# GpSimd's product with C of a tile's second unit behind the fifth unit's drive, softplus in PSUM, and three other changes

### Which function is being tuned?

```python
# layer 0, per pixel of the sequence; 256 channels d, 16 states n
u = silu(conv1d(x_in));  dt, B, C = split(u @ W_xproj.T)
delta = softplus(dt @ W_dt.T + b_dt)
h[d, n] = exp(delta[d] * A[d, n]) * h[d, n] + delta[d] * u[d] * B[n]
y[d] = sum_n h[d, n] * C[n] + u[d] * D[d]
out = (y * silu(z)) @ W_out.T
# layer 3
out = conv3x3(x) + ifft2(einsum("bcxy,kcxy->bkxy", fft2(x)[:16, :16], fft2(padded w)[:16, :16])).real
```

### What does the change do?

Five things change. (1) GpSimd's product of unit 1 moves one step down, behind the drive of unit 4, and TensorE's sums of units 1 and 2 come one step later. (2) Softplus writes in place in PSUM; two copies on ScalarE, a step later, bring delta to SBUF, and VectorE's product du of half 1 reads PSUM. (3) At the start the image loads no longer wait for the weights, preparing small constants moves behind the first group norm, the first tile's copies are signalled by quarter, and VectorE forms the drive of unit 0 of tile 0. (4) In layer 3 TensorE's transform yields the three row-shifted versions at once (96 columns for 32), ScalarE scales them, and VectorE and GpSimd make the left and right taps by one add and one subtract; all 36 tap products go to one bank. (5) The split of layer 3's weights moves in part into the last group norm.

```diff
@@ order of products and sums @@
+def read_by_pool(w):
+    k = w % UNITS
+    return unit(w - 1) if k == 2 else unit(w) if k in (3, 5) else None
...
 def due(q):
-    return q + 2 if on_pool(q) or held(q) else q + 1
+    if q % UNITS == 1:
+        return q + 3
+    return q + 2 if on_pool(q) or held(q) or q % UNITS == 2 else q + 1
...
@@ GpSimd, in step w, after the drive of unit w + 2 @@
-                q = unit(w)
-                if q is not None and on_pool(q):
+                q = read_by_pool(w)
+                if q is not None:
...
@@ ScalarE @@
             def steps_of_time(t):
                 act.preload_act_table_set(SOFTPLUS)
+                for h in range(HALVES):
+                    act.wait_ge(S["dt_ready"], HALVES * t + h + 1)
+                    act.activation(mid_ps[h][:, :], mid_ps[h][:, :], ACT.Softplus,
+                                   bias=dt_b[:, h:h + 1]).then_inc(S["sp_ready"], 1)
+                act.preload_act_table_set(LN_EXP)
+
+            def keep_delta(t, h):
...
+                act.wait_ge(S["sp_ready"], HALVES * t + h + 1)
+                act.activation(delta[:, h, :], mid_ps[h][:, :], ACT.Copy).then_inc(S["delta_ready"], 1)
...
@@ VectorE @@
-                if t is not None and d == 1:
-                    dve.wait_ge(S["delta_ready"], t + 1)
+                if t is not None and d == 0:
+                    dve.wait_ge(S["delta_ready"], HALVES * (t + 1))
+                    if t == 0:
+                        dve.tensor_tensor(du[:, 0, :], mid_ps[0][:, :], u[0][:, 0, :], ALU.mult).then_inc(S["du0_ready"], 1)
...
-                    dve.tensor_tensor(du[:, 1, :], delta[:, 1, :], u[t % U_BUFS][:, 1, :],
+                    dve.tensor_tensor(du[:, 1, :], mid_ps[1][:, :], u[t % U_BUFS][:, 1, :],
...
+                if q == 0:
+                    dve.wait_ge(b_in[0], spread_done)
+                    dve.wait_ge(du_first[d], 16)
+                    dve.tensor_tensor(chain[0][:, d, :], du_rep[0][:, d, :], b_sb[0], ALU.mult).then_inc(S["drive0_ready"], 1)
...
@@ layer 3, VectorE (GpSimd makes the taps of y = 2 in the same way) @@
+            def side_taps(y):
+                base = x_tap[:, 3 * y + 1, :]
...
                 for r in range(2):
+                    dve.tensor_tensor(x4[:, :, r, :], b4[:, :, 1 - r, :], s4[:, :, r, :], ALU.mult)
+                dve.tensor_tensor(x_tap[:, 3 * y, :], base, rot_cos, ALU.mult).then_inc(S["rot1_done"], 1)
+                dve.wait_ge(S["rot1_done"], y + 1)
+                dve.tensor_tensor(x_tap[:, 3 * y + 2, :], x_tap[:, 3 * y, :], cross, ALU.add).then_inc(S["xt_ready"], 1)
+                dve.wait_ge(S["xt_ready"], 2 * y + 1)
+                dve.tensor_tensor(x_tap[:, 3 * y, :], x_tap[:, 3 * y, :], cross, ALU.subtract).then_inc(S["xt_ready"], 1)
...
```

More of the change, by code:

```diff
@@ L50 @@
 BC_BANKS = 4
-WINS1, W2_AT, W3_AT, CONV_AT = 3, 6, 6, 5
+WINS1, W2_AT, W3_AT = 3, 6, 6
 TURN_LAG, DFT_LAG, TURNED_LAG, KEEP_LAG = 1, 2, 3, 4
@@ L131, in shape_tables @@
     fw = np.zeros((W, MODES, 2))
-    fw[:, :, 0], fw[:, :, 1] = np.cos(two_pi * np.outer(w, fr)), -np.sin(two_pi * np.outer(w, fr))
+    fw[:, :, 0], fw[:, :, 1] = np.cos(two_pi * np.outer(w + 1, fr)), -np.sin(two_pi * np.outer(w + 1, fr))
     cos_h, sin_h = np.cos(two_pi * np.outer(hh, fr)), np.sin(two_pi * np.outer(hh, fr))
[L134 to L139, removed]
+    fh = np.zeros((H, 2, 3, 2, MODES))
+    for ky in range(3):
+        c, s = (f(two_pi * np.outer(hh + ky, fr)) for f in (np.cos, np.sin))
+        fh[:, 0, ky] = np.stack([c, -s], 1)
+        fh[:, 1, ky] = np.stack([s, c], 1)
+    rot = np.zeros((2, MODES, 2, MODES))
+    for r in range(2):
+        rot[0, :, r, :] = np.cos(two_pi * fr)[:, None]
+        rot[1, :, r, :] = (1, -1)[r] * np.sin(two_pi * fr)[:, None]
     ta = np.zeros((4, 2, MODES, TILES, ROWS, 4, 2))
@@ L245, in build @@
         tab_b = take(T)
-        fw, fh, rot = take(2 * MODES), take(4 * MODES), take(4 * T)
+        fw, fh, rot = take(2 * MODES), take(12 * MODES), take(2 * T)
+        rot_cos, rot_sin = rot[:, 0:T], rot[:, T:2 * T]
         win = [take(6 * PADW).rearrange("p (r w) -> p r w", r=6) for _ in range(2)]
@@ L284, in build @@
             x_tap = prods[1]
+            middle = x_tap.rearrange("p (y x) (b f c) -> p x b y f c", x=3, b=4, f=4)[:, 1]
         v_parts += [sb(f"v_part{2 + k}", [C, SIZE], F32R)[:, :] for k in range(2)]
@@ L318, in build @@
         b_in, c_in = [sem(f"b_in{g}") for g in range(GROUPS)], {g: sem(f"c_in{g}") for g in c_sb}
+        delta_first, du_first = ([sem(f"{n}_first{d}") for d in range(QUADS)] for n in ("delta", "du"))
         stored = [sem(f"stored{p}") for p in range(2)]
@@ L346, in build, with replicated @@
         rep_done, spread_done = 16 * QUADS, 16 * STATES
+        def replicated(h, n):
+            return rep_done * (n - 1 if h == 0 else n)
         block = ctx.enter_context(nc.Block())
@@ L365, in replicate, with replicate_first @@
                     sp.dma_start(dst[h][:, d, :], part).then_inc(signal[h], 16)
+            def replicate_first():
+                sp.wait_ge(S["delta_ready"], HALVES)
+                for d in range(QUADS):
+                    part = delta[32 * d:32 * (d + 1), 0, :].unsqueeze(1).broadcast_to([32, STATES, T])
+                    sp.dma_start(delta_rep[0][:, d, :], part).then_inc(delta_first[d], 16)
+                    if d == 0:
+                        sp.wait_ge(S["du0_ready"], 1)
+                    part = du[32 * d:32 * (d + 1), 0, :].unsqueeze(1).broadcast_to([32, STATES, T])
+                    sp.dma_start(du_rep[0][:, d, :], part).then_inc(du_first[d], 16)
             def spread(dst, t, row, signal):
@@ L374, in _ @@
                     t = tile_at(w, f"b{g}")
-                    if t is not None:
+                    if g == 1 and w == AT["b0"]:
+                        spread(b_sb[1], 0, B_ROW + 1, b_in[1])
+                    if t is not None and (t or g != 1):
                         sp.wait_ge(S["dts_ready"], t + 1)
+                        if t == 1 and g == 0:
+                            sp.wait_ge(S["drive0_ready"], QUADS)
                         if t:
-                            sp.wait_ge(S["drive_ready"], UNITS * (t - 1) + GROUPS + g + 1)
+                            sp.wait_ge(S["drive_ready"], UNITS * (t - 1) + GROUPS + g)
                         spread(b_sb[g], t, B_ROW + g, b_in[g])
@@ L388, in _ @@
                     t = tile_at(w, f"rep{h}")
-                    if t is not None:
-                        sp.wait_ge(S["delta_ready"], t + 1)
+                    if t == 0 and h == 0:
+                        replicate_first()
+                    elif t is not None:
+                        sp.wait_ge(S["delta_ready"], HALVES * (t + 1))
                         if t:
@@ L439, in _ @@
             group_norm(0)
-            pe.wait_ge(S["prep_dve"], D_CONV + 2)
             pe.wait_ge(S["prep_pool"], 3)
@@ L484, in _ @@
                 q = unit(w)
-                if q is not None and not on_pool(q):
+                if q and not on_pool(q):
                     bcast_c(q)
-                for q in (w - 2, w - 1):
+                for q in (w - 3, w - 2, w - 1):
                     if unit(q) is not None and due(q) == w:
@@ L505, in _ @@
                     if t:
-                        pe.wait_ge(S["delta_ready"], t)
+                        pe.wait_ge(S["delta_ready"], HALVES * (t - 1) + 1)
+                    if t == 1:
+                        pe.wait_ge(S["du0_ready"], 1)
                     mm(mid_ps[0][:, :], center, g_tile).then_inc(S["cen_ready"], 1)
@@ L510, in _ @@
                     pe.wait_ge(S["sq_ready"], t + 1)
+                    if t:
+                        pe.wait_ge(S["du1_ready"], t)
                     if t >= 3:
@@ L529, in _ @@
                         mm(mid_ps[h][:, :], w_dt[:, h, :], dts[t % 2]).then_inc(S["dt_ready"], 1)
+                if w == AT["dt"] + 1:
+                    bcast_c(0)
             pe.wait_ge(S["kernels_in"], KERNELS_IN)
@@ L652, in _, with tap @@
             group_norm(3)
-            pe.wait_ge(S["grstd_ready"], 4)
+            pe.wait_ge(S["dftw_ready"], TILES)
+            pe.wait_ge(S["conv2_done"], 2 * TILES)
             pe.wait_ge(S["dftt_ready"], 16 * TILES)
[L656 to L659, removed]
+            for b in range(4):
+                for f in range(4):
+                    dst, fy = spec_ps[b][:, 96 * f:96 * (f + 1)], 4 * b + f
+                    mm(dst, dft_wt[:, 2 * fy, :], fh[:, 0:96], stop=False)
+                    m = mm(dst, dft_wt[:, 2 * fy + 1, :], fh[:, 96:192], start=False)
+                m.then_inc(S["spec_ps"], 1)
+            def tap(k, first=False, last=False):
+                for j in range(4):
+                    m = mm(o_ps[:, C * j:C * (j + 1)], x_tap[:, k, C * j:C * (j + 1)], w3[:, k, :],
+                           start=first and j == 0, stop=last and j == 3)
+                return m
+            pe.wait_ge(S["base_ready"], 5)
```

(132 more changed lines are left out.)

28 lines of the change are left out of this document (12 added, 16 removed), and 2 rows, old and new, of the table AT.

### What did one profiled run look like?

One profiled execution on the slowest core, in us unless ns is written; L12 is line 12 of the kernel. 1 busy time (PEld: TensorE's weight loads), 2 busy tenths in 40 slices (PEclk: granted clock), 3 DMA queues, 4 the chain that ended last, 5 costly groups with the idle time before them and its releaser, 6 DMA issues.

```text
span 2441.7 us, 23884 instructions; the slowest of 8 cores (2431.5 to 2441.7 us)
## 1 busy us (share of the span) xinstructions
PE 1808.1 (74%) x6962; PEld 815.0 (33%) x6962; DVE 2255.3 (92%) x2220; ACT 1372.7 (56%) x2259; POOL 2093.2 (86%) x684
## 2 busy tenths in 40 slices
PE   1676677767767767677776767777469899799888
PEld 0222222222222222222222222222125555598777
DVE  3399999999999999999999999999969999799888
ACT  0566667666666666666666666666533222365322
POOL 1499999999999999999999999999949899666356
PEclk9888888888888888888888888888689999899899
DMA  5577777667777756777766767776610000000001
GB/s 162 95 113 117 105 113 119 98 98 115 115 106 117 115 95 106 116 110 106 124 103 96 114 116 106 113 118 98 103 48 1 1 0 0 2 14 13 10 27 44
DMA packets 123250, 205.74 MB, mean 84 GB/s; under 512 B 23792, under 2 KB 28912, under 8 KB 121968
## 3 DMA queue, kind: packets, MB, share of 16 engines
q1 hardware_dynamic: 120288, 202.72, 50.2%
q10 hardware_dynamic: 2832, 1.49, 0.3%
HBM read 13.29 MB, written 4.19 MB: 7 GB/s over the span
## 4 chain that ended last, share of the span: by engine, by line
POOL 37%; issue 16%; PE 15%; DVE 14%; DMA 7%; ACT 6%; SPq 3%; ACTq 1%; POOLq 0%; DVEq 0%
POOL arena L1008 21%; PE bank L424 15%; DMA arena<-arena 6%; POOL arena L1018 6%; POOL over L1027 5%; SPq L365 3%; DVE arena L1171 3%; DVE arena L1179 3%; POOL over L1030 3%; DVE v_part L1306 3%; ACT bank L728 2%; POOL arena L998 2%; POOL over L1033 1%; ACT L733 1%; DVE arena L1316 1%
## 5 line engine op out<-in xcount | busy, mean ns | idle before, releaser
L1171 DVE TENSOR_TENSOR_SCAN arena<-bank,state,arena 128x512 f32<-128x512 f32 x1024 | 1225.7, 1262 | 30.4 <-issue 20.1
L1008 POOL TENSOR_TENSOR arena<-arena 128x2048 f32<-128x2048 f32 x256 | 1165.9, 4582 | 12.0 <-DMA arena<-arena 12.0
L728 ACT ACTIVATE bank<-arena,a_neg 128x512 f32<-128x512 f32 x1024 | 697.5, 687 | 526.3 <-DVE arena L1171 524.7
L424 PE MATMUL bank<-arena,w_early 128*128 128x512 f32 x960 | 536.6, 682 | 94.1 <-ACT arena L782 35.6
L424 PE MATMUL bank<-arena,sum_sel 128*32 128x512 f32 x2048 | 314.4, 702 | 312.2 <-DVE arena L1179 307.1
L1018 POOL TENSOR_TENSOR arena<-arena 128x2048 f32<-128x2048 f32 x96 | 433.6, 4516 | 65.8 <-ACT state L717 65.8
L424 PE MATMUL bank<-arena,w_c 128*128 128x512 f32 x704 | 387.6, 685 | 94.2 <-DVE arena L1187 92.3
L1179 DVE TENSOR_TENSOR arena<-arena,bank 128x2048 f32<-128x2048 f32 x160 | 362.5, 2266 | 15.5 <-PE bank L424 15.2
L424 PEld LDWEIGHTS bank<-arena,w_early 128*128 128x128 f32 x960 | 192.0, 216 | 446.8 <-issue 376.9
L424 PEld LDWEIGHTS bank<-arena,w_c 128*128 128x128 f32 x704 | 151.6, 220 | 297.6 <-issue 156.7
L424 PE MATMUL bank<-v_part,w_hl 128*128 128x256 f32 x1728 | 228.1, 292 | 21.2 <-DVE v_part L1306 19.1
(11 more groups left out here) (135 smaller groups left out, 1890.2 us busy)
## 6 DMA issues: line engine op xcount, KB each, us to landing
arena<-arena SPq DMA_DIRECT2D x512, 256.0 KB, 4.8
arena<-arena SPq DMA_DIRECT2D x768, 64.0 KB, 4.0
xres<-in_x SPq DMA_DIRECT2D x8, 1024.0 KB, 12.3
out<-arena SPq DMA_DIRECT2D x16, 256.0 KB, 2.0
arena<-over SPq DMA_DIRECT2D x32, 64.0 KB
arena<-in_w SPq DMA_DIRECT2D x2, 576.0 KB, 5.3
arena<-in_t_rot SPq DMA_DIRECT2D x1, 1024.0 KB, 6.0
arena<-in_conv_rows ACTq DMA_DIRECT2D x1, 512.0 KB
```

The lines of the kernel that those rows point to most:

```text
L424: return pe.matmul(dst, lhs, rhs, start=start, stop=stop)
L728: act.activation(da_ps[i % DA_BANKS][:, :], delta_rep[h][:, d, :], ACT.Exp, scale=a_neg[:, QUADS * k + d:QUADS * k + d + 1]).then_inc(S["d ...
L1008: pool.tensor_tensor(chain[q % X_BUFS], du_rep[h], b_sb[g].unsqueeze(1).broadcast_to([C, QUADS, T]), ALU.mult).then_inc(S["drive_ready"], 1)
L1171: dve.tensor_tensor_scan(x, da_ps[i % DA_BANKS][:, :], x, state[:, QUADS * k + d:QUADS * k + d + 1], ALU.mult, ALU.add).then_inc(S["scan_r ...
```

### How fast was the old version?

| | us |
|---|---|
| time, median of 3 runs (lowest to highest) | 2445.35 (2438.97 to 2497.81) |
| the profiled execution's own time | 2443.88 |
| its span | 2441.7 |
| VectorE busy | 2255.3 (92%) |
| GpSimd busy | 2093.2 (86%) |
| TensorE busy | 1808.1 (74%) |
| ScalarE busy | 1372.7 (56%) |

### What happened to the run time?

The edit hardly moved the run time (-0.41%).

| | before | after |
|---|---|---|
| time, median of 10 runs each (us) | 2444.97 | 2434.20 |
| ratio after to before, 95% interval | | 0.9959 (0.9946 to 0.9971) |
| span of the profiled execution, slowest core | 2441.7 | 2429.3 |
| the same, core 1 | 2434.0 | 2427.4 |
| VectorE busy | 2255.3 | 2222.2 |

The change makes the kernel 0.4% faster, between 0.3% and 0.5%: 7 to 13 us, where 27 were forecast. It is 2427.4 us for the kernel after, and 2434.9 and 2434.5 us for the kernel before on the two chips of the experiments.

A forecast was written before the change was run, and what follows sets the result against it. It took VectorE and GpSimd together to bound layer 0's tile, GpSimd's chain closing the loop. Tiles 15, start 4 and layer 3 8 us sum to 27: 2445 - 27 = 2418 us, range 2393 to 2434.

The forecast's parts named there:

- the start would give back 4 us: Start: scans waited 9.12 us for the first drive; quartered copies and a VectorE drive return about half, less later delta: 4 us.
- the tiles would give 0.5 us each: Layer 0's tiles: moving the product and softplus in PSUM together save 0.5 us a tile, 15 us over 31 tiles.
- The move of the product: Layer 0's tile: GpSimd's 1.94 us wait goes, but mostly moves to the product of unit 3; 0.2 us a tile left.
- Softplus in PSUM: Layer 0's tile: VectorE's du, 1.64 us with both operands in SBUF, is freed; 0.3 us reaches GpSimd's chain.
- VectorE's idle time of 0.55 us: Layer 0's tile: VectorE's idle time before the scans, taken as all there was to gain: 0.55 us a tile.
- GpSimd's chain: Layer 0's tile: GpSimd, busy without a break after its 1.94 us wait, closes the loop with the next tile's first drive.
- layer 3 would give 8 us: Layer 3: three rotations for eight shorten ScalarE's 24.71 us idle before the nine taps' sum by a third: 8 us.
- the copies on ScalarE: Layer 0's tile: the two more copies on ScalarE fit in its gaps; no time was charged for them.

### Why was the prediction wrong?

The main cause of the small gain of 0.4%: the start of the program became longer by 16 us, nearly all that the tiles had gained. 13.5 us of it come from two edits that meet there: the image loads went out without waiting for the weights, and VectorE's statistics of the image, which had run while it came in, were set behind the weights. With the second half of the image loads waiting for the weights again, and nothing else changed, the kernel took 2419.64 us instead of 2434.20, and 0.9904 of the kernel before instead of 0.9959.

- That the start would give back 4 us: this is the step that failed. It counted the stretch behind the first group norm, which did shorten by 3.8 us (61.11 to 57.29; which of the edits to the start did it was not tried), and gave no term to two others. The first is the way to the group norm. All eight image loads now go out at once beside the weights, 8.39 MB beside 1.49 MB, and the last weight came at 39.1 us, where it had come at 25.3. VectorE's wait for the weights, which had stood ahead of the last quarter of the statistics, now stood ahead of all of them, so they ran behind both transfers, and their aggregate, the row that sums them up, moved from 44.7 to 58.2 us. Each edit alone does no such harm. With the second half of the image held back as before, the weights came at 24.0 us and the aggregate at 43.1. With VectorE's wait behind the statistics, and the loads as in the change, the aggregate came at 36.7 us and the cores whose granted clock was 0.88 or more ended 14.8 us sooner. The Trainium skill, in "DMA: Bandwidth & Descriptors", section "Queues, rings and completion order", states that each DMA engine takes turns between the queues it has work for, packet by packet. That the weights' 2832 small packets then wait behind packets of the image's 1152 larger ones is an inference from it; the traces fit it (39.1 against 24.0 us) but do not show the turns.
- The second is the first tile, 6.1 us longer. GpSimd's drive of its fifth unit waited 5.87 us for a copy by DMA, and the product of the second unit, which could have been done in that time, stood behind it. With the old order of products and sums the drive waited 1.92 us and the first tile took 55.1 us instead of 59.0. The other 2.3 us (52.8 us before) stay open.
- That the tiles would give 0.5 us each, 15 us in all: 53.02 to 52.49 us, 15.8 us over 30 tiles, but by luck in part, as two errors of opposite sign cancel. The move of the product was given 0.2 us and is worth 0.05 (52.56 us a tile with the old order, 52.50 with the new on the same core). Its wait for a saved state moved to the product of the fourth unit, as forecast, 1.94 us before and 1.52 after, and a wait of 0.30 us for a copy by DMA, which the prediction did not have, took most of the rest. Softplus in PSUM was given 0.3 us and is worth 0.48 (52.97 us a tile with the old softplus): with one operand in PSUM VectorE's product of delta and u no longer holds up GpSimd. The Trainium skill, in "SBUF — State Buffer", section "Who interferes with whom", states that a VectorE instruction with two SBUF inputs contends with a GpSimd instruction that reads SBUF, and that one with at most one such input, outside the modes that use two ports, does not. By that rule the gain lies with softplus, and the trace agrees (GpSimd's two drives beside that product took 9.48 us with the old softplus, 9.02 with the new).
- That VectorE's idle time of 0.55 us caps the gain of a tile: it did not. That idle time is still 0.54 us after the change, as VectorE's own work shrank with its product (1.64 to 0.67 us), and with the saved state moved, as told next, a tile is 1.03 us shorter than before.
- That GpSimd's chain closes the loop of a tile, and in it the state saved behind softplus: shown by saving that state ahead of softplus, which took the wait away and 0.50 us from each tile (51.99 us; 2416.87 us in all).
- That layer 3 would give 8 us: 7.1 measured, of 10.4 us at the taps' sum; this is read from the traces, and neither how the other 3.3 were lost nor which edit gave the gain was tried. That the copies on ScalarE fit in its gaps: no run tries them alone, but the tile's gain (0.48 us) is as large as that of GpSimd's drives (0.46), which leaves little room for a cost of the copies.

The range ended at 2434 us, the measured time is 2434.2. With the start's 19.6 us (13.5 and 6.1) left out of its sum, the forecast missed the size; it had the direction.

### What carries over to other kernels?

Before a wait at the start of a kernel is moved, write down what each engine does while data arrive: work that ran beside a transfer is lost time once it stands behind another one, and unblocking a large load can make small loads beside it late, here by 15 us. Neither edit cost anything alone; together they cost 13.5 us, so moves of a wait and of a load are weighed together. When a wait is taken from a chain, look for the next operation in it that waits for the same kind of thing: here the wait went from one product to the next because both hang on a saved state, and one of them stands behind a block of table loads; moving the saved state was worth more than moving the product. And look at the first pass through a loop by itself: an order that suits the steady state can put useful work behind a transfer that is late only once.

### What did the runs show of the hardware?

- A product of VectorE with both operands in SBUF (128x512) took 1.58 and 1.64 us beside GpSimd's work, and 0.67 with one operand in PSUM. Where VectorE began it 0.05 us ahead of GpSimd's (72.95 against 73.00 us, core 1 of before), it took 0.69 us, and GpSimd's 128x512 product took 1.76 us instead of 1.26: the one that began later was the slower one. Layer 3 shows the same once more: with GpSimd making the last taps beside it, VectorE's add took 1.65 us, and without it, 6 us later, 0.69 (timeline of after, slowest core):

```profile
2312.87 1.65 DVE L1485 TENSOR_TENSOR over<-over,arena 128x512 f32<-128x512 f32 x1
...
2314.05 1.63 POOL L1135 TENSOR_TENSOR over<-over,arena 128x512 f32<-128x512 f32 x1
...
2318.64 0.69 DVE L1485 TENSOR_TENSOR over<-over,arena 128x512 f32<-128x512 f32 x1
```

- The weights' loads, 1.49 MB, landed at 24.0 us with 4 MB of image queued beside them and at 39.1 us with 8 MB, and ScalarE issued the last of them at 34.3 us instead of 21.1: here the issuing of one queue went slower while the other had more queued.
